# Second attention's logits on 32-row tiles, one bank per key group

**Profile.** One profiled execution on the slowest core, in us unless ns is written; L12 is line 12 of the kernel. 1 busy time (PEld: TensorE's weight loads), 2 busy tenths in 40 slices (PEclk: granted clock), 3 DMA queues, 4 the chain that ended last, 5 costly groups with the idle time before them and its releaser, 6 DMA issues.

```text
span 279.5 us, 5713 instructions
## 1 busy us (share of the span) xinstructions
PE 245.4 (88%) x2283; PEld 219.5 (79%) x2283; DVE 141.0 (50%) x376; ACT 91.9 (33%) x253; POOL 98.6 (35%) x102
## 2 busy tenths in 40 slices
PE   8988988899798999698999979987999999999910
PEld 8886877788697878687999979877899899996610
DVE  0166935767834766644746775364464333331205
ACT  0928742314523016412612212203333233333400
POOL 4035001296021395021347022217567455522220
PEclk9999999999999999999999979999999999999975
DMA  7603895005001005001000000354999211210036
GB/s 273 276 2 113 331 416 219 0 0 227 2 0 25 0 15 212 2 0 26 0 0 4 0 2 2 76 155 117 370 370 356 88 47 54 59 42 27 18 106 205
DMA packets 11169, 29.63 MB, mean 106 GB/s; under 512 B 1700, under 2 KB 5908, under 8 KB 10884
## 3 DMA queue, kind: packets, MB, share of 16 engines
q1 hardware_dynamic: 8116, 23.74, 23.3%
q0 software_dynamic: 1872, 3.84, 4.7%
q10 hardware_dynamic: 1152, 1.64, 1.7%
HBM read 25.33 MB, written 3.88 MB: 105 GB/s over the span
## 4 chain that ended last, share of the span: by engine, by line
PE 51%; DVE 16%; POOL 14%; issue 11%; ACT 4%; DMA 3%; POOLq 0%; DVEq 0%; ACTq 0%
PE banks L1486 6%; PE banks L1419 5%; PE banks L1615 5%; PE banks L1297 4%; POOL experts L573 4%; POOL parts L634 4%; PE banks L1436 3%; PE banks L1639 3%; PE banks L1609 3%; PE banks L1506 3%; POOL rstd_a L528 2%; DVE experts L908 2%; POOL front L628 2%; PE banks L1345 2%; POOL experts L578 2%
## 5 line engine op out<-in xcount | busy, mean ns | idle before, releaser
L634 POOL DMA_INDIRECT parts<-front,entry_rows x19 | 20.2, 1064 | 31.4 <-DVE front L1235 31.1
L1419 PE MATMUL banks<-experts,front 96*96 96x208 f32 x160 | 29.3, 339 | 1.3 <-DVE experts L1015 1.3
L1419 PEld LDWEIGHTS banks<-experts,front 96*96 96x96 f32 x160 | 25.9, 163 | 4.0 <-DVE experts L1015 2.0
L573 POOL TENSOR_TENSOR experts<-experts 96x416 f32<-96x416 f32 x20 | 23.6, 1187 | 13.3 <-DVE experts L1015 13.3
L1015 DVE TENSOR_TENSOR experts<-banks,constants 96x416 f32<-96x416 f32 x40 | 21.4, 581 | 11.3 <-PE banks L1419 5.9
L528 POOL TENSOR_TENSOR rstd_a<-variance_a,constants 128x2 f32<-128x2 f32 (+1 forms) x8 | 6.9, 860 | 55.5 <-DVE variance_a L901 36.3
L1615 PE MATMUL banks<-probs_by_key,experts 128*128 128x128 f32 x192 | 25.7, 284 | 0.0
L1615 PEld LDWEIGHTS banks<-probs_by_key,experts 128*128 128x128 f32 x192 | 22.6, 191 | 1.9
L628 POOL DMA_INDIRECT front<-moe_in,entry_rows x20 | 19.5, 975 | 12.4 <-issue 5.2
L1287 PE MATMUL banks<-constants 128*128 128x96 f32 x188 | 23.4, 276 | 0.0
L1639 PE MATMUL banks<-experts,probs_by_key 128*128 128x192 f32 (+1 forms) x114 | 22.0, 329 | 0.7 <-ACT probs_by_key L857 0.7
(11 more groups left out here) (208 smaller groups left out, 452.2 us busy)
## 6 DMA issues: line engine op xcount, KB each, us to landing
experts<-wgu SPq DMA_DIRECT2D x6, 768.0 KB, 5.6
experts<-wgu SPq DMA_DIRECT2D x8, 576.0 KB, 9.9
patches<-xp SPq DMA_DIRECT2D x6, 384.0 KB, 5.3
experts<-wdn SPq DMA_DIRECT2D x1, 2304.0 KB, 13.1
experts<-wdn SPq DMA_DIRECT2D x8, 288.0 KB, 6.7
front<-fw SPq DMA_DIRECT2D x1, 1840.0 KB, 6.9
front<-fw SPq DMA_DIRECT2D x1, 776.0 KB, 9.0
attended<-xp SPq DMA_DIRECT2D x2, 384.0 KB, 7.5
```

Source lines behind the costliest of these rows:

```text
L573: pool.tensor_tensor(to, w.tmp[:, n % 2, :, 0], w.tmp[:, n % 2, :, 1], ALU.add).then_inc(rope_add, 1)
L634: pool.indirect_dma_start(parts, bass.IndirectOffsetOnAxis(ent_rows[:, 1, j:j + 1], 0), xy[:, j * D:j * D + D], None).then_inc(y_out, 16)
L1419: last = mm(w.ps[(2, 3, 0)[n % 3]][0:C, CT * e:CT * e + CT], wqk2[:, k, (n + 4) % 5, e, :], real(w.fTb, k), start=(k == 0), stop=(k == 1))
```

**Timings so far.**

- time, median of 3: 280.55 us (279.51 to 281.08)
- profiled execution, its own time: 281.31 us
- its span in the trace: 279.5 us
- granted PE clock, mean: 0.976
- PE busy: 245.4 us, 88% of the span
- DVE / ACT / POOL busy: 141.0 / 91.9 / 98.6 us
- chain of work that ended last: PE 51%, DVE 16%, POOL 14%, issue 11%, ACT 4%, DMA 3%

**Reference program.**

```python
q = apply_rope(q.reshape(B, S, 12, 64), cos, sin)      # B = 32, S = 26
k = apply_rope(k.reshape(B, S, 3, 64), cos, sin)
k = jnp.repeat(k, 4, axis=2)
v = jnp.repeat(v.reshape(B, S, 3, 64), 4, axis=2)
scores = jnp.einsum('bhqd,bhkd->bhqk', q, k) / jnp.sqrt(jnp.float32(64))
scores = jnp.where(causal[None, None], scores, jnp.finfo(scores.dtype).min)
attn = jax.nn.softmax(scores, axis=-1)
out = jnp.einsum('bhqk,bhkd->bhqd', attn, v)
```

**Change tried.** Keys are no longer spread, and queries and keys carry no mask rows. The logits of each key group go to a bank of their own. In each bank one product over 128 rows with a new constant `causal_rows` (an identity repeated for the four heads) writes the causal mask of all eight images. On top of it come, for each image and each half of the channels, three products over 32 rows, one for each key group, at row positions 0, 32 and 64 of the array, with 104 stationary and 26 moving columns. DVE takes one maximum and one subtraction over all three banks. The order of the columns in the softmax becomes group, image, key.

```diff
             w.fTb = carve(2 * GT * 128, C)
-            w.qr_all = carve(2 * R * CT).rearrange("p (e i r q) -> p e i r q", e=2, i=GI, r=R)
-            w.qr = w.qr_all[0:C]
+            w.qr = carve(2 * R * CT, C).rearrange("p (e i r q) -> p e i r q", e=2, i=GI, r=R)
             w.tmp = carve(2 * 4 * CT, C).rearrange("p (b m e i q) -> p b m e i q", b=2, m=2, e=2, q=S)
             w.kr = carve(2 * CT, C).rearrange("p (e i k) -> p e i k", e=2, k=S)
-            w.kbd2_all = carve(2 * GI * G * S).rearrange("p (e i g k) -> p e i g k", e=2, i=GI, g=G)
-            w.kbd2 = w.kbd2_all[0:C]
             w.v2 = tokens()
             w.sc = carve(NR * S)
             w.s3 = w.sc[0:104, :].rearrange("p (h k) -> p h k", k=S)
+            w.s4 = w.sc[0:104, :].rearrange("p (g i k) -> p g i k", g=G, i=GI)
+            w.by_group = banks[0:104, 4 * s:4 * s + G, 0:CT].rearrange("p g (i k) -> p g i k", k=S)
...
-                    if n == 0 and g < 2:
-
-                        pool.wait_ge(rope_add, g * 5 + 1)
-                        for e in range(2):
-                            last = pool.tensor_tensor(
-                                w.kbd2[:, e], w.kr[:, e].unsqueeze(2).to_broadcast([C, GI, G, S]),
-                                const("group_of_row", C).unsqueeze(1).unsqueeze(3).to_broadcast([C, GI, G, S]),
-                                ALU.mult)
-                        last.then_inc(kbd2_ready, 1)
-
...
-            def mask_rows(w):
-                act.activation(w.qr_all[C:C + S, 0].rearrange("p i r q -> p (i r) q"),
-                               eye[C:C + S, C:C + S].unsqueeze(1).to_broadcast([S, GI * R, S]), ACT.Copy)
-                act.activation(w.kbd2_all[C:C + S, 0].rearrange("p i g k -> p (i g) k"),
-                               mask1[C:C + S].unsqueeze(1).to_broadcast([S, GI * G, S]), ACT.Copy).then_inc(mask_b, 1)
-
...
-            def keys(g):
-
-                w = B[g]
-                act.wait_ge(rope_add, g * 5 + 1)
-                for n in range(G):
-                    last = act.activation(w.kbd2[:, :, :, n, :], w.kr, ACT.Identity,
-                                          scale=const("group_of_row", C)[:, n:n + 1])
-                last.then_inc(kbd2_ready, 1)
 
...
-            def softmax(g, n, w, rows):
-
-                s3 = w.s3
-                banks = [w.ps[(1 if n == 0 else 0) + t][0:rows, 0:12 * S].rearrange("p (h k) -> p h k", h=12)
-                         for t in range(GT)]
+            def softmax_a(g):
+                w = A[g]
+                scores = [w.ps[1 + t][:, 0:12 * S].rearrange("p (h k) -> p h k", h=12) for t in range(GT)]
                 for t in range(GT):
-                    dve.wait_ge(s_done[n], g * GT + (t + 1))
-                    dve.tensor_reduce(mx[w.s][0:rows, 12 * t:12 * t + 12], banks[t], AX.X, ALU.max)\
-                       .then_inc(max_ready[n], 1)
+                    dve.wait_ge(s_done[0], g * GT + (t + 1))
+                    dve.tensor_reduce(mx[w.s][:, 12 * t:12 * t + 12], scores[t], AX.X, ALU.max).then_inc(max_ready[0], 1)
                 for t in range(GT):
-                    dve.wait_ge(max_ready[n], g * GT + (t + 1))
-                    last = dve.tensor_tensor(s3[:, 12 * t:12 * t + 12, :], banks[t],
-                                             mx[w.s][0:rows, 12 * t:12 * t + 12].unsqueeze(2).to_broadcast([rows, 12, S]),
+                    dve.wait_ge(max_ready[0], g * GT + (t + 1))
+                    last = dve.tensor_tensor(w.s3[:, 12 * t:12 * t + 12, :], scores[t],
+                                             mx[w.s][:, 12 * t:12 * t + 12].unsqueeze(2).to_broadcast([128, 12, S]),
                                              ALU.subtract)
-                last.then_inc(sub_ready[n], 1)
+                last.then_inc(sub_ready[0], 1)
+
+            def softmax_b(g):
+                w = B[g]
+                most = mx[w.s][0:104, :].rearrange("p (g i) -> p g i", g=G)
+                dve.wait_ge(s_done[1], g + 1)
+                dve.tensor_reduce(most, w.by_group, AX.X, ALU.max).then_inc(max_ready[1], 1)
+                dve.wait_ge(max_ready[1], g + 1)
+                dve.tensor_tensor(w.s4, w.by_group, most.unsqueeze(3).to_broadcast([104, G, GI, S]),
+                                  ALU.subtract).then_inc(sub_ready[1], 1)
 
...
                     last = dve.tensor_tensor(
                         w.p2[:, t, :, :, 0:S],
-                        w.sc[0:104, t * 12 * S:(t + 1) * 12 * S].rearrange("p (i g k) -> p g i k", i=IPT, g=G),
-                        rc[w.s][0:104, 12 * t:12 * t + 12].rearrange("p (i g) -> p g i", i=IPT).unsqueeze(3)
+                        w.s4[:, :, IPT * t:IPT * t + IPT],
+                        rc[w.s][0:104, :].rearrange("p (g i) -> p g i", g=G)[:, :, IPT * t:IPT * t + IPT].unsqueeze(3)
                         .to_broadcast([104, G, IPT, S]), ALU.mult)
...
-                pe.wait_ge(rope_add, g * 5 + 5)
-                pe.wait_ge(kbd2_ready, g + 1)
-                pe.wait_ge(mask_b, 1 if g < 3 else 2)
+                pe.wait_ge(rope_mul, g * 5 + 4)
                 pe.wait_ge(v2_ready, g + 1)
                 if g == 2:
 
                     pe.wait_ge(ranks_read, 1)
-                for t in range(GT):
-                    for i in range(IPT):
-                        for e in range(2):
-                            last = mm(w.ps[t][0:104, G * S * i:G * S * (i + 1)],
-                                      w.qr_all[0:(C + S, C)[e], e, IPT * t + i].rearrange("p r q -> p (r q)"),
-                                      w.kbd2_all[0:(C + S, C)[e], e, IPT * t + i].rearrange("p g k -> p (g k)"),
-                                      start=(e == 0), stop=(e == 1))
-                    last.then_inc(s_done[1], 1)
+                for n in range(G):
+                    mm(w.ps[n][0:104, 0:CT], const("causal_rows"), mask1.unsqueeze(1).to_broadcast([128, GI, S]),
+                       start=True, stop=False)
+                pe.wait_ge(rope_add, g * 5 + 5)
+                for i in range(GI):
+                    for e in range(2):
+                        for n in range(G):
+                            rows = slice(32 * n, 32 * n + 32)
+                            last = mm(w.ps[n][0:104, S * i:S * i + S], w.qr[rows, e, i].rearrange("p r q -> p (r q)"),
+                                      w.kr[rows, e, i], start=False, stop=(i == GI - 1 and e == 1), tile_position=(32 * n, 0))
+                last.then_inc(s_done[1], 1)
 
...
-    put("group_of_row", row[:C, None] // J == np.arange(G))
+    put("causal_rows", np.tile(row[:, None] - C == key, (1, R)))
```

More of the change, by code:

```diff
@@ L57 @@
                   ("mask1", S), ("head_of_row", HC),
-                  ("group_of_row", G), ("turn", 4 * S), ("before", 128), ("ones", 128),
+                  ("causal_rows", R * S), ("turn", 4 * S), ("before", 128), ("ones", 128),
                   ("unrouted", 1), ("steps", MOST), ("less", E * E),
@@ L324, in build_tower @@
         s_done = [sem("s_done_a"), sem("s_done_b")]
-        mask_a, mask_b = sem("mask_a"), sem("mask_b")
+        mask_a = sem("mask_a")
         max_ready = [sem("max_ready_a"), sem("max_ready_b")]
@@ L340, in build_tower @@
         rope_mul, rope_add = sem("rope_mul"), sem("rope_add")
-        kbd2_ready = sem("kbd2_ready")
         p2_ready = sem("p2_ready")
@@ L740, in b1 @@
                                    scale=small[:, 6 + c:7 + c]).then_inc(ut_ready, 1)
-                if g in (0, 3):
-                    mask_rows(w)
             def b2(g):
@@ L815, in _ @@
             b2(2)
-            keys(2)
             copy_ranks()
             b2(3)
-            keys(3)
             b3(2)
@@ L970, in a4 @@
             def a4(g):
-                w = A[g]
-                softmax(g, 0, w, 128)
+                softmax_a(g)
             def a5(g):
@@ L1019, in b3 @@
             def b3(g):
-                softmax(g, 1, B[g], 104)
+                softmax_b(g)
                 weigh(g)
@@ L1127, in _ @@
             b2(3)
-            softmax(2, 1, B[2], 104)
+            softmax_b(2)
             weigh(2)
-            softmax(3, 1, B[3], 104)
+            softmax_b(3)
             b4(2)
```

**After the run.** Change in run time: +1.6%.

| | before | after |
|---|---|---|
| median | 280.03 us (279.11 to 281.08) | 284.81 us (284.44 to 284.95) |
| ratio to the kernel before | | 1.0165 (95% interval 1.0114 to 1.0216) |
| profiled execution, its span | 281.31 us, 279.5 us | 284.95 us, 283.1 us |
| granted PE clock of that execution | 0.976 | 0.977 |
| granted PE clock of the others | | 0.967, 0.963 |

The change costs 1.65%, about 4.6 us. The median of the kernel before is now over four executions, three of them those shown ahead of the prediction. One execution of 290.78 us was slow, over 1.5% above the fastest, and is left out of the range and the ratio; the median is over all four.

The account below looks back on a forecast made before the run. PE was taken to bound the kernel, DVE's softmax right behind. Groups 0 and 1 lose 1.05 us each, group 2 1.43, group 3 nothing: 3.5 us in sum, giving 284.0 us, between 280.6 and 286.5.

Parts of the forecast that it names:

- the sum of 3.5 us: Total loss over the logits of groups 0, 1 and 2: 1.05 us each in 0 and 1, 1.43 in group 2.
- The mask products: New PE work before each group's logits: three products of 208 columns, six records of 0.176 us, together 1.05 us.
- The narrow products: PE's logits: 96 records for 32, priced by loading 104 stationary columns; three tiles side by side, 3.2 to 3.5 us against 3.16.
- The strongest way to the other side: Narrow products issue at 17 ns a record, 96 in 1.6 us; with masks PE needs 2.7 us, giving about 279.4 us.
- POOL's spreading of the keys: Before the logits of groups 0 and 1: 2.41 us of spreading, but only 0.38 us of cost, since PE works until 64.59.
- The unhidden maximum: DVE's softmax behind the last product: one maximum of 624 elements, 0.81 us, replaces 0.48, 0.33 us more.
- Loss per group: At the logits: groups 0 and 1 lose 1.43 - 0.38 = 1.05 us each, group 2 loses 1.43.
- Group 3's logits: PE's logits of group 3 lie behind DVE's work on group 2 and cost nothing more.
- That the terms add up: Masks, 1.05 us a group, and narrow products, 3.2 to 3.5 us, were priced separately and added on PE's path.

**Why the prediction came out as it did.**

The prediction said 284.0 us, between 280.6 and 286.5, and slower with a chance of 0.72. Measured were 284.81 us, a ratio of 1.0165 (1.0114 to 1.0216). The direction came out, and the number too, but partly by luck: POOL's wait, which the change removes, was set too small, so that the sum of 3.5 us was too large for what it covered (2.9 us), and the other 1.5 to 1.7 us were not in it. Part of those is the clock, for which the sum had no term.

**Main cause.** Most of the loss is the three mask products per group, which are new work on a path that PE already fills, together with the single maximum that no product hides any more. The kernel before, given just these two and none of the narrow products, took 283.28 us, a ratio of 1.0105 (1.0058 to 1.0152): 2.9 of the 4.6 us.

**The mask products, said to be 1.05 us each time.** They took 1.06 us in groups 1 and 2 of the changed kernel's chain. That held.

**The narrow products, said to cost the load of their 104 stationary columns, 3.2 to 3.5 us a group, and so nothing less than before.** At the full clock 96 records took 3.05 and 3.09 us. The lower bound was a little high: 32 wide records took 2.92 us, 91 ns each and not 99, where PE had work up to them. The median load lasted 167 ns over 32 rows and 170 ns over 96 and 122 rows. The Trainium skill, page "TensorE: Matmul & The Clock Gate", section "LDWEIGHTS (loading the stationary operand)", says that a load's time goes by its columns and not by its rows; by those two durations the trace agrees. Side by side, the narrow ones came out at 3.05 / 96 = 32 ns a record. The page "TensorEngine Tiling (Array Packing)" of the Trainium skill says in "Key Properties" that different tiles can load and multiply in parallel; beside the 91 ns of a wide record, the trace agrees. The strongest way to the other side, 17 ns a record and 279.4 us, did not happen.

**POOL's spreading of the keys, said to hold up the logits by only 0.38 us in groups 0 and 1, although its pieces before the logits fill far more of the chain.** The reasoning held, and the wait was set too small. With ACT doing the spreading, so that POOL's 2.41 us left the path, the kernel before became 278.66 us, 1.4 us less by the ratio (0.9951, 0.9919 to 0.9982). In the trace the way from the products ahead to the end of the logits was 0.62 us shorter in group 0. So POOL was worth 0.6 to 0.7 us a group. In the changed kernel the mask products swallowed this.

**The unhidden maximum, said to cost 0.33 us a group.** In the trace, from the start of the last maximum to the end of the subtraction it went from 1.26 to 1.65 us in group 1, 0.39 more, so this term was a little small. In the kernel before, one maximum alone gave 281.06 us, a ratio of 1.0029 (0.9994 to 1.0064), which a time of that precision cannot tell from none.

**Loss per group, said to be 1.05 us in groups 0 and 1 and 1.43 in group 2.** The chains gave 0.96 for group 1 and 1.24 for group 2. Group 0 cost 1.87, and here lies the step that failed: the sum had no term for the clock. Behind group 0's narrow products the granted clock was 0.50, 1.2 GHz, for more than three microseconds, and the patch products after it took 5.60 us where the kernel before needed 4.11. PE had been issuing matmuls without a pause for over eight microseconds. Not all of the 1.49 us counts, since without the fall PE waits for DVE behind the patch products (0.64 us in the kernel with masks and one maximum but wide products). In that kernel, which had no fall there, the stretch around group 0's logits cost 0.82 us more than in the kernel before, so that 1.05 of the 1.87 us belong to the narrow products and the fall behind them. The profiled execution of before had a fall too, elsewhere, which cost it 1.69 us. In the changed kernel's three executions the mean clock was 0.977, 0.967 and 0.963; with masks and maximum but wide products it was 0.978 to 0.981 in four.

**Group 3's logits, said to lie behind DVE's work on group 2 and to cost nothing.** That held, narrowly. With its masks, PE ended them at 162.34 us in the changed kernel, and DVE was busy with group 2's weights until 162.61 us.

**That the terms add up.** The prediction treated masks and narrow products as separate prices. With the mask products taken out of the changed kernel, 3.2 us should have come back. It took 284.91 us (283.3 to 286.3), and its mean clock was between 0.941 and 0.954: 192 narrow records in a row took 8.83 us, with the clock at 0.50 in their latter half, where 96 take 3.1 at the full clock. In the trace, of one of the two longer executions, the fall of the clock took back what the masks had cost; a last load that was 1.25 us longer than the changed kernel's came on top. This does not contradict the main cause, which is a statement on what was added to the kernel before. It means that a version of the change without masks would not be a clearly faster kernel.

**What stays open.** It is not settled what in the narrow products the clock answers to. With their moving columns doubled from 26 to 52, at no cost in PE's time, the kernel without masks went from 284.91 to 283.53 us, and its clock from between 0.941 and 0.954 to between 0.948 and 0.970. The ratios, 1.0145 (1.0075 to 1.0214) and 1.0088 (1.0051 to 1.0126), overlap. Moreover the doubled runs were taken on another chip. The same edit to the complete changed kernel gave 283.6 to 286.3 us, with no clear gain. The 1.5 us between the changed kernel and the one with masks, maximum and wide products do not rest on separate intervals. Of the 1.6 us between the two traces, 1.05 lie where the narrow products and the fall behind them are, and 0.4 in the last loads. Whether the narrow products bring such a fall in most executions of the complete kernel is not shown. Its three executions took 284.95, 284.66 and 284.44 us at mean clocks of 0.977, 0.967 and 0.963, so that the longest had the highest. Falls come without narrow products too: one at 164 us in the kernel before, and one near 50 us, ahead of all of these products, in two of the kernels that have them.

**What to carry to other kernels.**

Before taking work from an engine that the chain names, look at what the next engine was doing until then: POOL stood on the chain with 2.41 us of spreading for each of two groups, and removing it was worth 0.6 to 0.7 us a group. A product that was split into narrow ones on three row tiles was no cheaper here, where the number of stationary columns stayed (3.05 us against 2.92), and a mask that rode along in spare rows for nothing becomes work of its own once those rows are given up. When a product's form changes, compare the granted clock of the stretches behind it before adding up durations, and do not expect the removal of one piece to give back its duration.

**What was not expected of the hardware.**

The granted clock fell to 0.50 while PE had matmuls in every microsecond. In the kernel without masks this held from about 155 to 165 us, while PE's last wait had ended at 134.08 us, during and behind 192 records of 32 x 104 with 26 moving columns. The wide form of the same logits, 122 x 104 with 78 moving columns, had no fall at the logits in any of the four traces that have it. The kernel before had a fall behind a wait of 1.35 us; the kernel with masks and wide products had a wait of 1.25 us at the same place, and its clock stayed at 1.00. Doubling the moving columns of a narrow product left 96 records at 3.14 us, against 3.12 with 26.
